# Two stacked transformer layers on eight cores: new step order, raw weights cut by ScalarE, PSUM banks from a list

## The chip, the cores and the metric

The kernel runs on the 8 cores of one Trainium2 chip, the same program on each, with 4 of the 32 sequences per core. The metric is the time of one execution in device microseconds, that of the slowest core. A profile shows one such execution on its slowest core. The engines are named as in the profile: PE (TensorE; PEld are its weight loads), DVE (VectorE), ACT (ScalarE), POOL (GpSimd) and SP (the queue that issues most DMAs).

## The reference

Two layers, each attention and then a feed-forward part, both behind a layer norm and with a residual; x is (32, 512, 256) in float32.

```python
x = x + L0_attn(layernorm(x))   # 16 heads of 16, one key and one value head for all; softmax(q k^T * scale) v, then w_out
x = x + L0_ffn(layernorm(x))    # (x / s_in) and (kernel / s_k) rounded to float8_e4m3fn, product, * (s_in * s_k), + bias
x = x + L1_attn(layernorm(x))   # 16 heads with own keys and values, causal, plus slope_h * (j - i)
x = x + L1_ffn(layernorm(x))    # x W + b + x (up_aux (lora_up (lora_down down_aux)))
```

## The kernel before

Layer 0 is `layer_mqa`, layer 1 is `layer_causal`. Work is cut into steps, and each step is a kind with a sequence number c (0 to 3 on a core) and an index k. The string `ORDER` lists all steps of both layers; a plus marks layer 1. `joint_order` turns the string into a list, and `in_order` hands it to each engine in turn: an engine does its share of each step, in the order of the list, and skips the others. Engines meet only at semaphores, so the place of a step in the string sets its place in each engine's queue and nothing between engines.

The steps of one sequence in layer 0: `load_x`, `stat1` and `norm1` give the normalised x; `xt` transposes it on PE (two blocks k), ACT copies it out of PSUM and `cut_x` splits it into an upper and a lower part of reduced precision (`DIRECT` names blocks of the first sequence that ACT and DVE write straight from PSUM, upper part and remainder). `qk`, `kv` and `v` are the projections. `split_qk`, `split_kv`, `load_q` and `load_k` bring queries and keys into the operand tiles, by DMA. For each head and each block of 128 queries, `max` is a score matmul whose rows DVE reduces to a maximum (L831). After 16 maxima `split` cuts them, `m` transposes them on PE, and `load_m` puts them by DMA under the queries as two more rows, so that `exp`, the transposed score matmul, already has the maximum subtracted when ACT takes its exponential (L606). `pv` multiplies with the values, `otr`, `ont`, `out` bring the result back to rows, with w_o. `norm2`, `over`, `exponent`, `magic`, `fp8`, `ft`, `ffn`, `finish` are the FP8 feed-forward part; `magic` and `fp8` are lines L768 to L779. Layer 1 is alike, with a causal mask.

The score tiles use 62 or 64 of the 128 rows of the array, heads 0 to 7 the first half, heads 8 to 15 the second. `warm` and `fill` are matmuls on an idle tile; the fillers lie in the second half. Which of the splits DVE does in place of POOL is a set, `ON_VECTOR`.

At the start SP loads x and the constants of layer 0. ACT issues the eight raw weights of layer 1 (`load_raw`), the last two being wo1T and W1T. The step `lora` multiplies the low-rank weights on PE with copies on ACT, and DVE adds the product to W1 and cuts it (`cut_whole_f`). The step `cut` lets POOL cut the other raw blocks of layer 1 into upper part and remainder (`cut_whole_weights`), and `park` stores all parts in DRAM, to be fetched when layer 0 has done with their space. The step `weights` is the scaling and cutting of layer 0's own weights: k = 0 on DVE (`first_weights`), k = 1 the FP8 scale of the kernel, begun on DVE and ended on POOL, where w_o is cut as well (`other_weights`). `m` of the first sequence waits for all of that (`late_weights`).

PSUM has 3 banks for `max` tiles, 4 for the other tiles and one for `pv`. Banks are given out in turn:

```python
n = slots[ring] % sizes[ring]
slots[ring] += 1
banks[L, kind, c, k] = n, last.get((ring, n))
```

The second value is the step that had the bank before; PE waits until that tile has been read (`wait_bank`).

## Time and profile before

| | |
|---|---|
| three runs | 524.92, 525.53, 525.98 us, median 525.53 |
| the profiled execution | 523.86 us |
| its span, first to last instruction, slowest core (core 5) | 522.0 us |
| spans of the eight cores | 513.0 to 522.0 us |
| mean granted clock of PE on that core | 0.951 of full speed |
| HBM read, written | 15.03 MB, 6.95 MB |

The span is what the rows further down divide; what lies between it and the execution's time is before the first and behind the last instruction. A granted clock of 1.00 is PE's upper level, 0.50 its lower one; a number between is a stretch that has some of both. PE's busy time counts a matmul from its start to a modelled end, so two tiles that run beside each other are counted once, and a busy PE is not a PE at its peak. The idle time in brackets in a timeline is that of the engine ahead of the row, with what ended it.

### The profile page before, as it was taken

Reading aid. Unit: us, or ns where it says so; the run is one execution under the profiler, and the core shown is the slowest. Engines: PE = TensorE matmul, PEld = TensorE weight load, DVE = VectorE, ACT = ScalarE, POOL = GpSimd, SP = SyncE. Lnnn points to the kernel's source line nnn. Section 1 sums busy time; section 2 is a strip of 40 time slices with the busy share of each in tenths; the row PEclk is TensorE's granted clock in tenths of the full one; section 3 lists DMA queues with packets and bytes.
Section 4 is the critical chain, followed back from the end, with each engine's and each line's share of the span. In section 5 each row is a group of like instructions: output and inputs, shape, how many; then the busy total and the mean of one; then the engine's idle time right before and its main releaser. Section 6 shows DMA issues by size and latency. Waiting matters only on the chain.

```text
span 522.0 us, 10511 instructions; the slowest of 8 cores (513.0 to 522.0 us)
## 1 busy us (share of the span) xinstructions
PE 493.8 (95%) x3558; PEld 280.4 (54%) x3558; DVE 402.9 (77%) x1120; ACT 303.5 (58%) x576; POOL 232.5 (45%) x275
## 2 busy tenths in 40 slices
...
GB/s 127 137 79 38 72 48 33 63 254 72 80 39 34 12 54 113 54 137 108 118 97 152 116 95 68 100 173 63 121 46 62 84 84 63 63 46 40 43 41 41
DMA packets 29965, 42.72 MB, mean 82 GB/s; under 512 B 3990, under 2 KB 18604, under 8 KB 29644
## 3 DMA queue, kind: packets, MB, share of 16 engines
...
q8 instruction: 29, 0.48, 0.5%
...
HBM read 15.03 MB, written 6.95 MB: 42 GB/s over the span
## 4 chain that ended last, share of the span: by engine, by line
PE 74%; DVE 12%; POOL 4%; DMA 3%; issue 3%; ACTq 2%; ACT 1%; SPq 0%; DVEq 0%; POOLq 0%
PE ps_pv L499 9%; PE ps_rest L1313 8%; PE ps_pv L1335 8%; PE ps_rest L478 7%; PE ps_rest L1345 6%; PE ps_max L465 6%; PE ps_max L1285 6%; DVE maxima L831 5%; PE ps_rest L1376 4%; PE ps_rest L557 2%; ACTq L1429 2%; PE ps_rest L1307 2%; DMA xin<-in_x 2%; PE ps_rest L536 2%; PE ps_rest L1361 2%
## 5 line engine op out<-in xcount | busy, mean ns | idle before, releaser
L831 DVE TENSOR_REDUCE maxima<-ps_max 128x1 f32<-128x512 f32 x256 | 160.8, 682 | 16.8 <-PE ps_max L465 16.3
L606 ACT ACTIVATE probs<-ps_rest 128x512 f32<-128x512 f32 x256 | 136.1, 605 | 28.6 <-PE ps_rest L478 25.0
L1669 DVE CUSTOM_DVE_ANT_0 ps_max<-ps_max,mask 128x512 f32<-128x512 f32 (+3 forms) x256 | 120.3, 516 | 34.9 <-PE ps_max L1285 33.8
L1448 ACT ACTIVATE probs<-ps_rest 128x512 f32<-128x512 f32 x160 | 86.2, 611 | 42.2 <-PE ps_rest L1313 38.3
L465 PE MATMUL ps_max<-k_op,q_op 62*128 62x512 f32 x256 | 103.5, 487 | 7.3 <-DVE maxima L831 6.0
L478 PE MATMUL ps_rest<-q_op,k_op 64*128 64x512 f32 x256 | 92.9, 449 | 0.0
L1285 PE MATMUL ps_max<-k_heads,q_op 62*128 62x512 f32 (+3 forms) x256 | 76.3, 375 | 3.9 <-DVE maxima L1669 3.5
L1313 PE MATMUL ps_rest<-q_op,k_heads 64*128 64x512 f32 (+3 forms) x256 | 74.2, 372 | 0.0
L499 PE MATMUL ps_pv<-probs,v_op 128*32 128x512 f32 x512 | 69.4, 613 | 0.0
L465 PEld LDWEIGHTS ps_max<-k_op,q_op 62*128 62x128 f32 x256 | 45.7, 197 | 40.7 <-DVE maxima L831 29.8
L478 PEld LDWEIGHTS ps_rest<-q_op,k_op 64*128 64x128 f32 x256 | 42.3, 187 | 41.3 <-ACT probs L606 22.0
L1285 PEld LDWEIGHTS ps_max<-k_heads,q_op 62*128 62x128 f32 x256 | 41.4, 186 | 26.5 <-DVE maxima L1669 17.0
L1313 PEld LDWEIGHTS ps_rest<-q_op,k_heads 64*128 64x128 f32 x256 | 40.7, 188 | 0.0
L1669 DVE DVE_READ_ACCUMULATOR2_ANT maxima<- 128x1 f32 x256 | 36.4, 142 | 0.0
L1579 POOL TENSOR_SCALAR neg_mean<-meanvar 128x2 f32<-128x2 f32 (+1 forms) x12 | 3.1, 262 | 65.3 <-DVE meanvar L1709 56.0
L1307 PE MATMUL ps_rest<-identb,maskb 64*128 64x128 bf16 x192 | 27.1, 221 | 0.4 <-ACT probs L1448 0.4
L1376 PE MATMUL ps_rest<-xT,w_qk 128*128 128x512 f32 x96 | 27.1, 423 | 0.0
L447 PE MATMUL ps_pv<-xo 64*128 64x512 bf16 x64 | 25.7, 553 | 0.0
L1643 POOL TENSOR_SCALAR o_cols<-o_half 128x512 fp32r<-128x512 f32 x10 | 6.2, 619 | 39.3 <-issue 25.3
L1608 POOL TENSOR_SCALAR qparts<-qf 128x512 fp32r<-128x512 f32 x14 | 8.9, 633 | 32.5 <-issue 22.1
L1335 PE MATMUL ps_pv<-probs,v_first 128*32 128x512 f32 (+3 forms) x256 | 23.2, 455 | 0.0
L724 POOL TENSOR_SCALAR kparts<-kvf 32x512 fp32r<-32x512 f32 x4 | 2.4, 609 | 43.1 <-ACT kvf L664 43.1
...
## 6 DMA issues: line engine op xcount, KB each, us to landing
...
```

Source lines behind the costliest of these rows:

```text
L465: pe.matmul(ps_max[:, bank("max", c, k), :], q_op[rows, cp, h % HALF, i * P:(i + 1) * P], k_op[rows, cp, :], start=True, stop=True).then_i ...
L478: pe.matmul(ps_rest[:, bank("exp", b, p), :], k_op[at:at + KB, par, T * P:(T + 1) * P], q_op[at:at + KB, par, s % HALF, :], start=True, st ...
L499: mm = pe.matmul(ps_pv[VW * j:VW * (j + 1), q0:q0 + nq], v_op[:, cp, T, 0, :], probs[:, (NT * n + T) % RING, j, 0:nq], start=(T == 0), sto ...
L606: act.activation(probs[:, n % RING, j, :], ps_rest[:, bank("exp", b, p), :], ACT.Exp).then_inc(ps_out["exp"], 1)
L831: dve.tensor_reduce(at, ps_max[:, bank("max", c, k), :], AX.X, ALU.max).then_inc(ps_out["max"], 1)
L1285: pe.matmul(ps_max[:, bank("max", c, k), 0:keys], q_op[rows, cp, h % HALF, i * P:(i + 1) * P], k_op[rows, cp, h % HALF, 0:keys], start=Tru ...
L1307: pe.matmul(blocks[:, 0:gap + 1:gap, queries], maskb[rows, half, :], identb[rows, at:at + HALF_ROWS].unsqueeze(1).to_broadcast([HALF_ROWS, ...
L1313: mm = pe.matmul(whole[:, block_at * P:block_at * P + nq], k_op[at:at + KB, par, head, T * P:(T + 1) * P], q_op[at:at + KB, par, head, q0: ...
L1335: mm = pe.matmul(ps_pv[VW * j:VW * (j + 1), q0:q0 + nq], v_op[cp][:, T, quad * QUAD + j, :], in_probs(len(GROUPS) * n + group, T, j), star ...
L1376: mm = pe.matmul(ps[:, :], w_qk[:, wp, kt, k * P:(k + 1) * P], xT[:, xp, kt, :], start=(n == 0), stop=(n == len(TERMS) - 1))
L1448: act.activation(probs[:, m % RING, row, :], ps_rest[:, bank("exp", b, p), :], ACT.Exp).then_inc(ps_out["exp"], 1)
L1669: dve.tensor_tensor_reduce(row, row, mask[:, S - keys:S], 1.0, LOWEST, ALU.add, ALU.max, at).then_inc(ps_out["max"], 1)
```

## The change

The order is a new string, with one step more. The engines' queues are rearranged throughout.

- `raw` is ahead of SP's first query load. In it SP issues W1T and wo1T, which ACT issued before, the two tables of layer 1, and the two masks, which were among the first constants. ACT keeps six raw loads and issues them after the step `xt`.
- `cut` on ACT: it writes the upper parts of w_qk, w_v and w_o of layer 1 (`upper_whole_weights`); POOL only subtracts (`lower_whole_weights`).
- `weights` has three indices. k = 0 is as before. In k = 1 ACT writes the upper part of layer 0's w_o and POOL the remainder. k = 2 is the FP8 scale, a later step of its own.
- `m` of the first sequence waits for the constants only, `exp` for the first step of `late_weights`, and `ffn` for all five.
- The first tiles of layer 1 wait for the masks on PE and DVE.
- Banks come from a written list of digits, `BANKS`, one for each tile.
- `ON_VECTOR` is changed: `split_qk` of layer 0 and one `fp8` go from DVE to POOL; some cuts of layer 1 go the other way.

ACT and SP at the start of the program, ahead of ACT's first copy out of PSUM. Here `probs` is the space in which the raw weights lie, `k_heads` that of the cut parts, L672 (L691) the upper parts of `xt` and the queries, and L410 (L422) the first query load. ACT before:

```order
L1429 DMA probs<-in_lora_downT 100x4
L1429 DMA probs<-in_down_aux 100x256
L1429 DMA probs<-in_lora_upT 4x50
L1429 DMA probs<-in_up_auxT 50x256
L1429 DMA probs<-in_wqk1T 128x2x512
L1429 DMA probs<-in_wv1T 128x2x256
L1429 DMA probs<-in_wo1T 128x2x256
L1429 DMA probs<-in_W1T 128x2x256
L672 ACTIVATE xT<-ps_rest 128x512 x2
L672 ACTIVATE qparts<-ps_rest 128x512
L664 ACTIVATE kvf<-ps_rest 32x512
```

ACT now:

```order
L691 ACTIVATE xT<-ps_rest 128x512 x2
L1459 DMA probs<-in_lora_downT 100x4
L1459 DMA probs<-in_down_aux 100x256
L1459 DMA probs<-in_lora_upT 4x50
L1459 DMA probs<-in_up_auxT 50x256
L1459 DMA probs<-in_wqk1T 128x2x512
L1459 DMA probs<-in_wv1T 128x2x256
L691 ACTIVATE qparts<-ps_rest 128x512
L678 ACTIVATE kvf<-ps_rest 32x512
L678 ACTIVATE qf<-ps_rest 128x512
L1465 ACTIVATE probs<-ps_pv 4x256
L1467 ACTIVATE probs<-ps_pv 50x256
```

The copies of the transposed x stand ahead of the loads, which are six and not eight. SP before:

```order
L364 DMA bias<-in_bias 128x256
L364 DMA identb<-in_identb 128x128
L364 DMA mask<-in_mask 128x512
L364 DMA maskb<-in_maskb 128x256
L410 DMA q_op<-qparts 16x4x512 x3
L389 DMA k_op<-kparts 16x512 x3
```

SP now:

```order
L376 DMA bias<-in_bias 128x256
L376 DMA identb<-in_identb 128x128
L1173 DMA probs<-in_W1T 128x2x256
L1173 DMA probs<-in_wo1T 128x2x256
L1174 DMA q_aux<-in_q_aux 16x1536
L1175 DMA k_aux<-in_k_aux 16x512
L1176 DMA mask<-in_mask 128x512
L1177 DMA maskb<-in_maskb 128x256
L422 DMA q_op<-qparts 16x4x512 x3
L401 DMA k_op<-kparts 16x512 x3
```

Six loads stand between the last constant and the first query load, where there were the masks alone.

PE from its first instruction to the lora product. L439 (L451) is a warm-up, L529 (L541) the transpose of x, L536 (L548) a query block, L544 (L556) keys and values, L1260 (L1289) the lora product. Before:

```order
L439 MATMUL ps_max<-xo 128x512 x27
L529 MATMUL ps_rest<-ident,xin 128x128 x4
L439 MATMUL ps_max<-xo 128x512 x2
L529 MATMUL ps_rest<-ident,xin 128x128 x4
L439 MATMUL ps_max<-xo 128x512 x3
L536 MATMUL ps_rest<-xT,w_qk 128x512 x6
L439 MATMUL ps_max<-xo 128x512 x2
L544 MATMUL ps_rest<-xT,w_v 32x512 x6
L536 MATMUL ps_rest<-xT,w_qk 128x512 x6
L439 MATMUL ps_max<-xo 128x512
L1260 MATMUL ps_pv<-probs 4x256
```

Now:

```order
L451 MATMUL ps_max<-xo 128x512 x23
L541 MATMUL ps_rest<-ident,xin 128x128 x8
L451 MATMUL ps_max<-xo 128x512 x11
L548 MATMUL ps_rest<-xT,w_qk 128x512 x6
L556 MATMUL ps_rest<-xT,w_v 32x512 x6
L548 MATMUL ps_rest<-xT,w_qk 128x512 x6
L1289 MATMUL ps_pv<-probs 4x256
L451 MATMUL ps_max<-xo 128x512 x2
```

The transposes follow each other, with 23 warm-ups ahead and 11 behind them.

DVE from some maxima of the first sequence on. L831 (L852) is the reduction of a maximum tile, L858 (L879) statistics, L842 (L863) the first half of `split`, L724 and L726 a split of queries or of x in two operations, and L819 to L824 (L840 to L845) the scale chain. Before, from the 13th maximum on:

```order
L831 TENSOR_REDUCE maxima<-ps_max 128x1 x2
L724 TENSOR_SCALAR qparts<-qf 128x512
L726 TENSOR_TENSOR qparts<-qf,qparts 128x512
L831 TENSOR_REDUCE maxima<-ps_max 128x1
L819 RECIPROCAL inverse<-scales 128x2
L820 TENSOR_TENSOR s_prod<-scales 128x1
L821 TENSOR_SCALAR z_0<-kern,inverse 128x512
L822 TENSOR_SCALAR magic_0<-z_0 128x512
L824 TENSOR_SCALAR magic_0<-magic_0 128x512
L831 TENSOR_REDUCE maxima<-ps_max 128x1 x5
L724 TENSOR_SCALAR xT<-x_cols 128x512
L726 TENSOR_TENSOR xT<-x_cols,xT 128x512
```

Now, from the first maximum on:

```order
L852 TENSOR_REDUCE maxima<-ps_max 128x1 x11
L879 BN_STATS stats<-xin 128x6 x2
L852 TENSOR_REDUCE maxima<-ps_max 128x1 x3
L879 BN_STATS stats<-xin 128x6 x2
L884 BN_AGGR meanvar<-stats 128x2 x4
L852 TENSOR_REDUCE maxima<-ps_max 128x1 x4
L863 TENSOR_REDUCE maxima<-maxima 128x16
L866 TENSOR_REDUCE maxima<-maxima 128x16
L852 TENSOR_REDUCE maxima<-ps_max 128x1 x3
L840 RECIPROCAL inverse<-scales 128x2
L841 TENSOR_TENSOR s_prod<-scales 128x1
L842 TENSOR_SCALAR z_0<-kern,inverse 128x512
```

The query split is gone from DVE, the first `split` stands behind 18 maxima (before: 24), ahead of the scale chain.

The diff, cut to its core:

```diff
 ORDER = """
-5*warm norm1 warm load_q load_k 3*warm split_kv zero warm load_x 3*warm load_q 4*warm load_q cut+ load_k load_x
...
+10*warm norm1 13*warm 2*xt 2*warm split_kv 7*warm raw+ warm load_q load_k load_q warm load_k load_x load_q load_m
+load_x load_q weights qk kv qk lora+ fill weights fill 2*warm max fill cut+ 3*max 2*fill load_m fill 2*max 3*fill
...
-ONCE = ({"weights": 2, ...
+ONCE = ({"weights": 3, ...
+BANKS = """
+01230012012012012012012012013102201201201213020112320011223001122031021023011220301122301201012203121012302102101230
...
-ON_VECTOR = {(0, "cut_x", 0, 1), (0, "fp8", 0, 2), (0, "fp8", 0, 3), (0, "magic", 0, 3), (0,
-             "norm1", 0, 0), (0, "norm2", 0, 3), (0, "split_qk", 0, 3), (0, "split_qk", 1, 0), (0,
-             "split_qk", 1, 2), (1, "cut_ont", 0, 2), (1, "cut_ont", 1, 2), (1, "cut_x", 1, 2), (1,
-             "norm2", 0, 3), (1, "norm2", 1, 3), (1, "split_qk", 0, 1), (1, "split_qk", 1, 2)}
+ON_VECTOR = {(0, "cut_ont", 0, 3), (0, "cut_x", 0, 1), (0, "fp8", 0, 3), (0, "magic", 0, 3), (0,
+             "norm1", 0, 0), (0, "norm2", 0, 3), (1, "cut_ont", 0, 2), (1, "cut_ont", 1, 2), (1,
+             "cut_x", 0, 2), (1, "cut_x", 0, 3), (1, "norm2", 0, 3), (1, "norm2", 1, 3), (1,
+             "split_qk", 0, 1), (1, "split_qk", 1, 0), (1, "split_qk", 1, 2), (1, "split_qk", 2, 0),
+             (1, "split_qk", 2, 2)}
...
-    slots = {"max": 0, "rest": 0}
-    sizes = {"max": MAX_BANKS, "rest": REST_BANKS}
+    places = iter(int(digit) for digit in "".join(BANKS.split()))
...
-            n = slots[ring] % sizes[ring]
-            slots[ring] += 1
+            n = next(places)
...
-    LATE_STEPS = 6
+    LATE_STEPS = 5
...
                 if c == 0 and k == 0:
-                    pe.wait_ge(late_weights, LATE_STEPS)
+                    pe.wait_ge(consts_in, N_CONSTS)
                 pe.wait_ge(m_split, c * NQUAD + k + 1)
...
             elif kind == "ffn":
+                if c == 0 and k == 0:
+                    pe.wait_ge(late_weights, LATE_STEPS)
...
                     act.wait_ge(parked["cut"], parked["cuts"])
-                    act.wait_ge(late_weights, LATE_STEPS)
+                    act.wait_ge(late_weights, 1)
...
+        def upper_w_o():
+
+            act.wait_ge(consts_in, N_CONSTS)
+            act.activation(w_o[:, 0, :, :].rearrange("p k n -> p (k n)"), whole_o, ACT.Copy).then_inc(wo_upper, 1)
...
-            pool.wait_ge(first_in, N_FIRST)
-            link(pool.tensor_scalar(hi, whole_o, 1.0, 0.0, ALU.mult, ALU.add))
+
+        def lower_w_o():
+
+            hi, lo = (w_o[:, r, :, :].rearrange("p k n -> p (k n)") for r in range(2))
+            pool.wait_ge(wo_upper, 1)
             link(pool.tensor_tensor(lo, whole_o, hi.bitcast(F32), ALU.subtract))
...
-        def load_raw_aux():
-
+        def load_raw_rest():
+
+            places = {"w_f": whole_f.rearrange("p (k n) -> p k n", k=KT), "w_o": whole_o.rearrange("p (k n) -> p k n", k=KT)}
+            for name, place in places.items():
+                sp.dma_start(place, consts[name]).then_inc(raw_in, 16)
             sp.dma_start(q_aux, consts["q_aux"]).then_inc(aux_raw, 16)
             sp.dma_start(k_aux, consts["k_aux"]).then_inc(aux_raw, 16)
+            sp.dma_start(mask[:, :], consts["mask"]).then_inc(aux_raw, 16)
+            sp.dma_start(maskb[:, :, :], consts["maskb"]).then_inc(aux_raw, 16)
...
+        def upper_whole_weights():
+
+            act.wait_ge(raw_in, 16 * 8)
+            for at, one in ((at_qk, whole_qk), (at_v, whole_v), (at_o, whole_o)):
+                act.activation(parts[:, 2 * at:2 * at + one.shape[1]], one, ACT.Copy).then_inc(parked["upper"], 1)
...
-        def cut_whole_weights():
-
-            pool.wait_ge(raw_in, 16 * 8)
+        def lower_whole_weights():
+
             for n, (at, one) in enumerate(((at_qk, whole_qk), (at_v, whole_v), (at_o, whole_o))):
-                cut_weight(pool, at, one, parked["cut"], 2 * n)
+                w = one.shape[1]
+                hi, lo = parts[:, 2 * at:2 * at + w], parts[:, 2 * at + w:2 * at + 2 * w]
+                pool.wait_ge(parked["upper"], n + 1)
+                pool.tensor_tensor(lo, one, hi.bitcast(F32), ALU.subtract).then_inc(parked["cut"], 1)
```

## Rows read from the trace of the kernel before

**Rows 1.** The page, busy us, share of the span and count of each engine

```profile
PE 493.8 (95%) x3558; PEld 280.4 (54%) x3558; DVE 402.9 (77%) x1120; ACT 303.5 (58%) x576; POOL 232.5 (45%) x275
```

**Rows 2.** Stretches: busy us of each engine, granted clock, DMA share, GB/s

```profile
18.00:21.00 3.00, 3.00 (x9) 1.51 (x8) 0.60 (x1) 0.60 (x1) 0.00 (x0) 0.50 0.12 41
...
60.00:63.00 3.00, 3.00 (x10) 1.11 (x11) 0.69 (x1) 0.06 (x1) 0.00 (x0) 0.60 0.61 132
...
84.00:87.00 3.00, 3.00 (x21) 1.40 (x22) 2.97 (x7) 2.64 (x5) 2.92 (x5) 1.00 0.03 8
```

**Rows 3.** Timeline of the start: start us, us, engine, line, operation, idle before

```profile
9.04 5.67 ACTq L1429 DMA_DIRECT2D probs<-in_W1T  x1
...
9.47 0.48 DVE L812 TENSOR_SCALAR probs<-probs,scales 128x512 f32<-128x512 f32 x1
...
9.71 0.63 PE L529 MATMUL ps_rest<-ident,xin 128*128 128x128 f32 x4 [0.95 <-DVE xin L718]
...
11.41 0.23 DVE L807 TENSOR_TENSOR w_v<-probs,w_v 128x64 fp32r<-128x64 f32 x1
...
14.76 1.09 ACT L672 ACTIVATE xT<-ps_rest 128x512 fp32r<-128x512 f32 x2 [12.54 <-issue]
...
15.39 1.29 DVE L882 TENSOR_TENSOR xT<-ps_rest,xT 128x512 fp32r<-128x512 f32 x2 [3.76 <-ACT xT L672]
...
16.83 2.90 PE L536 MATMUL ps_rest<-xT,w_qk 128*128 128x512 f32 x6 [4.98 <-DVE xT L882]
...
19.53 1.08 PE L439 MATMUL ps_max<-xo 128*128 128x512 bf16 x2
...
20.05 2.37 PE L544 MATMUL ps_rest<-xT,w_v 128*32 128x512 f32 x6
...
22.25 1.56 PE L536 MATMUL ps_rest<-xT,w_qk 128*128 128x512 f32 x6
...
30.24 1.87 DVE L831 TENSOR_REDUCE maxima<-ps_max 128x1 f32<-128x512 f32 x3
```

**Rows 4.** Timeline, DVE from its first maximum on, and PE's first exponential tile

```profile
41.44 0.42 DVE L724 TENSOR_SCALAR qparts<-qf 128x512 fp32r<-128x512 f32 x1
...
41.90 0.69 DVE L726 TENSOR_TENSOR qparts<-qf,qparts 128x512 fp32r<-128x512 f32 x1
...
58.05 2.67 DVE L831 TENSOR_REDUCE maxima<-ps_max 128x1 f32<-128x512 f32 x4 [1.60 <-PE ps_max L465]
...
63.28 1.29 DVE L831 TENSOR_REDUCE maxima<-ps_max 128x1 f32<-128x512 f32 x2 [2.56 <-PE ps_max L465]
...
63.32 0.62 PE L478 MATMUL ps_rest<-q_op,k_op 64*128 64x512 f32 x2
```

**Rows 5.** Timeline of PE near 72 us, maxima (L465) and exponentials (L478)

```profile
72.31 0.39 PE L478 MATMUL ps_rest<-q_op,k_op 64*128 64x512 f32 x1
72.31 0.39 PE L465 MATMUL ps_max<-k_op,q_op 62*128 62x512 f32 x1
...
72.54 0.39 PE L478 MATMUL ps_rest<-q_op,k_op 64*128 64x512 f32 x1
```

**Rows 6.** Lines 773 and 779 by engine: count, duration ns min/median/max, first and last start

```profile
L773 POOL TENSOR_TENSOR xq<-z,magic x2: 2367/2370/2373, 147.0 to 210.3; 128x1024 bf16<-128x1024 f32 x2
L773 DVE TENSOR_TENSOR xq<-z,magic x2: 1222/1428/1634, 265.5 to 318.9; 128x1024 bf16<-128x1024 f32 x2
...
L779 POOL TENSOR_TENSOR xq<-xq,xn x2: 2135/2189/2243, 150.6 to 214.0; 128x1024 bf16<-128x1024 bf16 x2
L779 DVE TENSOR_TENSOR xq<-xq,xn x2: 923/954/984, 268.6 to 320.9; 128x1024 bf16<-128x1024 bf16 x2
```

**Rows 7.** DMA issues up to 40 us: KB, us from issue to landing

```profile
maskb<-in_maskb SPq DMA_DIRECT2D x1, 64.0 KB, 13.8
```

**Rows 8.** Stretches in the change of layers, columns as in rows 2

```profile
310.00:315.00 5.00, 3.09 (x13) 2.87 (x13) 4.97 (x12) 1.54 (x3) 3.86 (x5) 0.65 0.16 19
315.00:320.00 5.00, 5.00 (x17) 2.28 (x17) 4.84 (x14) 0.60 (x1) 2.79 (x5) 0.50 0.78 111
```

More of the change, by code:

```diff
@@ new lines @@
+load_q exp split_qk+ 2*max+ exp stat1+ 2*pv exp max+ 2*exp ft exp 3*max+ exp pv ffn norm1+ 2*exp 2*max+ exp ffn pv
+max+ exp load_q 2*max+ exp load_m exp load_res exp max+ pv max+ exp 2*max+ 2*exp otr 2*pv split+ m+ max+ exp 2*max+
+xt+ exp 2*max+ send+ otr xt+ pv 3*max+ otr ont 2*max+ finish max+ ont cut_ont max+ qk+ max+ exp+ split_qk+ 2*max+
+finish out 2*exp+ load_m cut_x+ 2*max+ stat2 max+ qk+ exp+ stat1+ split+ max+ cut_x+ stat2 exp+ 2*max+ out exp+ max+
+cut_ont stat2 max+ exp+ stat2 exp+ stat1+ max+ qk+ max+ split_qk+ pv+ m+ stat1+ exp+ norm2 max+ first+ over max+
@@ L138 @@
+keep+ 2*norm2+ bias+ ft+ 4*keep+ load_res+ ft+ store+ keep+ ffn+ bias+ ffn+ 2*keep+ store+ 8*keep+ 2*store+ 7*keep+
 """
@@ L676, in body @@
                 upper_part(kind, k)
+            elif kind == "weights" and k == 1:
+                upper_w_o()
             elif kind == "exp":
```

170 lines of the change are left out of this document (88 added, 82 removed).

## The prediction

> **What bounds the kernel now.** I read the page's busy shares first, then the stretches (busy time of each engine, granted clock), then the timeline of the first 80 us, and last the rows of the places that the new order touches. TensorE has the largest busy share, 95% against DVE's 77% [rows 1]. From some 65 us on it is the bound with DVE right behind it: in 84 to 87 us PE is busy for all of its 3.00 us at full clock, DVE for 2.97 [rows 2]. The loss lies ahead of that. In 18 to 21 us the granted clock is 0.50, which is the 1.2 GHz level, and in 60 to 63 us it is 0.60, a mixture of the two levels [rows 2]. So the first 65 us are a chain, and the reader is to see in the timeline [rows 3] who holds it. ACT issues the raw weights of the second layer, and the last load keeps it from 9.04 to 14.71. The transposes of x start on PE at 9.71, but their copy waits for ACT until 14.76; DVE takes the lower part at 15.39, and the first real matmul starts at 16.83. PE idles for some 5 us ahead of it and then works at 1.2 GHz: six matmuls of the queries take 2.90, and those of the keys end at 22.42, while the second query block at 22.25 takes 1.56. The chain then runs over the lora product to DVE, which reduces its first maximum at 30.24.
>
> From there to the first exponential tile (63.32) DVE has the work [rows 4]: maxima, statistics, a query split of 0.42 and 0.69, the scale chain, a cut of x. It also waits, 1.60 and 2.56, for PE, which runs fillers and the keys of batch 1 at the low clock.
>
> **The change, part by part.** The head start first. W1T and wo1T leave ACT's queue for SP's, and ACT copies the transposed x before it issues anything. The two blocks of transposes take 0.63 each and now follow each other, so they end near 11.0. Two copies of 1.09 together follow them, the second ends near 11.55; DVE's second lower part (half of 1.29) ends near 12.2. In the new order DVE scales the weights only then: from 9.47 to 11.64 that took 2.17. First matmul: 12.2 + 2.2 = 14.4, so 2.4 earlier than 16.83. If PE keeps 2.4 GHz, the queries and keys (six matmuls of 512 columns each) take 2 x 1.56 and end at 17.5, against 22.42: 4.9 earlier. If it drops to 1.2 GHz, the 11 warm-ups that now stand between transposes and queries take up to 0.54 each (two took 1.08 at 19.53), hold PE until 16.9, and 0.1 is lost. I take **3.5**, nearer the upper end: four warm-ups fewer stand ahead of the transposes, so that the gap there grows from 0.95 to about 2, far from the 5 us after which the 0.50 was seen, and the gap behind them shrinks to under 1. Everything up to DVE's first maximum moves with it, if the raw weights have landed by the lora step, near 20 us.
>
> Between the first maximum and the first exponential tile DVE loses the query split, 0.42 + 0.69 = **1.1**; GpSimd gets it, and nothing waits for that half of the heads until the 33rd maximum. Of the waits, 1.60 + 2.56 = 4.2, part goes: they came from PE at the low clock with the keys of batch 1 ahead of the first exponential, and these keys now stand behind it. Ends 0 and 4.2, I take half, **2.1**, since the clock may stay low here. The first split stands behind 18 maxima, not 24. The first transpose of maxima waited for GpSimd's whole scale chain; the new order lets it wait for the constants alone. That gate cost nothing before, but would have held an earlier split, so it is the condition of the gain and no gain of its own. By the 17th exponential tile both orders have sent PE the same steps (46 maxima, 64 fillers, the same products); a head start there lasts, as PE is the bound from then on.
>
> The copies that ACT takes over (w_o and three raw blocks) lie where ACT has nothing else; GpSimd keeps only the subtractions, and with its second clearing behind them it is still done before the statistics of batch 1 are. I cost this at nothing; if that cover is gone, x of batch 1 is late next. The added waits for the masks, ahead of layer 1's first tile some 200 us later, cost nothing. In SP's queue the new step puts six loads (W1T, wo1T, two tables, two masks) ahead of the first query load, which by the estimate above is due near 17. I cost it at nothing and make it a rival.
>
> The rest of the order: tiles on different halves of the array run beside each other when they are neighbours. At 72.31 a maximum and an exponential tile start together and take 0.39 each, and the next starts at 72.54, 0.23 later [rows 5]. Counted in the orders, 327 such neighbours become 339; 12 x 0.23 = 2.8, less where DVE or ACT is the slower. Ends 0 and 2.8, I take **1.4**. PE's busy share is 95%, its weight loads' 54% [rows 1]. The Trainium skill (Trainium Kernel Development and Optimization, Best Practices) says that matmul busy time is a poor measure of how near PE is to its limit, and that the share of weight loads is a better one; by it this term would be 0 and the result 519.8 in place of 518.4. The list of banks lets PE take the bank that is read out first; after the start its waits for banks are short, and I count nothing for it.
>
> Against it: the FP8 step of batch 2 goes from DVE back to GpSimd. Its two wide operations take 2.37 and 2.19 there, 1.43 and 0.95 on DVE [rows 6]: 2.2 more in a chain on which PE waits, in order, at the transposes of the FFN, and the PE steps ahead of them hardly change in number. Ends 0 and 2.2 (with a low clock behind it, rival C); I take a loss of **1.0**. Other steps change between the two engines about evenly: nothing, within 3 us either way. The tail behind the last exponentials keeps its order.
>
> Sum: 3.5 + 1.1 + 2.1 + 1.4 - 1.0 = 7.1. The profiled execution took 523.86, so 516.8; the median of the runs lies 1.67 above it, which gives 518.4, and I say **518**.
>
> **The rivals.** *A, most of the head start is not there.* PE falls to 1.2 GHz at its longer gap ahead of the transposes, or ACT is held by one of its six remaining loads as it was by the last (5.67). Then the first term is 0 to 1 and the waits stay: 1 + 1.1 + 1.4 - 1.0 = 2.5 at most, 523 to 524.4. For it: in 60 to 63 us PE is busy throughout and still below full clock [rows 2], so work alone has not kept the clock up. Against it: the 0.50 was seen only behind a gap of 5 us.
>
> *B, slower: SP's queue.* The six loads hold the first query and key loads. The last mask took 13.8 from issue to landing [rows 7]. If the 0.83 MB that now stand ahead move at 41 GB/s, as in 18 to 21 us [rows 2], they take 20 us more, and the keys land near 34, where the first maximum on DVE was at 30.24. It decides when the keys land after 32 or so, beyond which the 1.1 and 1.4 don't cover it; at 34 I put it at 528, with a low clock behind the hole. Against it: the DMA engines are busy for 0.12 of 18 to 21 us, so that rate is one of lacking work. The Trainium skill (DMA: Bandwidth & Descriptors, Queues, rings and completion order) says that each engine consumes a ring's descriptors in order; by that rule the query load stands behind all six, and the result is the 528. No load behind these six is in the trace to show it.
>
> *C, no change.* The FP8 chain of batch 2 stalls PE by its 2.2 and the clock falls. Such a stall stands in the trace: in 310 to 315 us PE is busy 3.09 of 5.00 at 0.65, then 5.00 at 0.50 [rows 8]: 1.9 + 3.09 x 0.35 + 5 x 0.50 = 5.5. With the 2.2 that takes 7.7 from the 8.1 of the other terms: 525.1.
>
> **How the numbers follow.** Forecast 0.60, A 0.21, B 0.10, C 0.09. A measurement of this kernel can tell 0.2%, 1.05 us, from no change: 524.5 to 526.6 is "same". Faster: the forecast, A and a little of C, 0.82; same: the rest of C, 0.08; slower: B, 0.10. All upper ends together (4.9 + 1.1 + 4.2 + 2.8 = 13.0) give 512.5; other moves may add a little, so the range starts at 511.5. It ends at 524.4, with A inside, and leaves out B and most of C.
>
> **What would show it.** Right: ACT copies x near 11, the first query matmul stands near 14.4 at full clock, DVE's first maximum near 26.7, the first exponential tile near 56.6; from there the stretches look as before, some 7 us earlier. Wrong: a first maximum near 30 (A) or later (B, with the key load late); a hole with a low clock near 260 us (C); or a head start at 75 us that is gone at 300, which would mean that DVE or the DMAs, not PE, set the pace of layer 0.

## The result

The median went from 525.7 us to 518.48 us (four runs each; 514.63 to 520.98 now), a ratio of 0.9866 with a 95% interval of 0.9817 to 0.9914. The forecast was 518. The profiled execution took 520.98 us with a span of 519.2 on its slowest core; before it was 523.86 and 522.0. The number was met; the working behind it was not. Two of its terms had the wrong sign or were missing, and they nearly cancel. The profiled execution is the longest of the four: the stretches below account for 2.8 us of its span, not for the 7.2 of the medians. Ratios and their intervals leave out executions in which one die ran slower or that lie over 1.5% above the fastest of their kernel; of e12 these are 518.24 and 519.15, in which neither die was slower.

The page first, and the stretches of the slowest core (core 5); the columns are those of [rows 1, 2]:

```profile
PE 491.1 (95%) x3558; PEld 278.2 (54%) x3558; DVE 401.5 (77%) x1121; ACT 306.8 (59%) x580; POOL 231.5 (45%) x270
```

```profile
18.00:28.00 10.00, 2.19 (x10) 1.22 (x9) 0.48 (x1) 1.18 (x2) 1.87 (x2) 0.75 0.73 160
28.00:36.00 8.00, 7.14 (x16) 1.93 (x14) 2.13 (x3) 3.26 (x6) 4.19 (x3) 0.50 0.23 73
50.00:60.00 10.00, 9.95 (x41) 4.96 (x42) 9.55 (x18) 1.91 (x4) 7.30 (x9) 0.52 0.03 7
250.00:275.00 25.00, 25.00 (x172) 13.41 (x174) 17.24 (x55) 20.95 (x41) 21.92 (x23) 1.00 0.96 140
310.00:315.00 5.00, 3.30 (x21) 2.10 (x21) 4.82 (x11) 3.52 (x7) 4.64 (x8) 1.00 0.98 111
315.00:335.00 20.00, 19.45 (x127) 11.02 (x127) 12.42 (x49) 8.87 (x15) 7.31 (x7) 0.57 0.39 67
```

The shares are those of [rows 1] to within a point. The reader is to see two things in the windows. In 18 to 28 us PE is busy for 2.19 of 10, DVE for 0.48, while the DMAs are busy for 0.73; behind that hole the clock is 0.50, and at 50 to 60 still 0.52. And in 250 to 275, where rival C had its hole, PE is busy for all of 25.00.

The timeline of the start, to be held against [rows 3] (start, length, engine, line; in brackets the idle time ahead and what ended it):

```profile
11.42 0.60 ACT L691 ACTIVATE xT<-ps_rest 128x512 fp32r<-128x512 f32 x1 [9.20 <-PE ps_rest L541]
...
12.05 1.29 DVE L903 TENSOR_TENSOR xT<-ps_rest,xT 128x512 fp32r<-128x512 f32 x2 [1.51 <-ACT xT L691]
...
15.46 1.66 PE L548 MATMUL ps_rest<-xT,w_qk 128*128 128x512 f32 x6 [1.33 <-DVE w_v L828]
...
17.79 1.90 SPq L422 DMA_DIRECT2D q_op<-qparts  x3
...
21.28 1.80 SPq L401 DMA_DIRECT2D k_op<-kparts  x3
...
27.72 1.02 PE L1289 MATMUL ps_pv<-probs 100*4 100x256 f32 x2 [7.81 <-DMA probs<-in_wv1T]
...
33.80 0.69 DVE L1695 TENSOR_TENSOR probs<-ps_pv,probs 128x512 f32<-128x512 f32 x1 [15.32 <-PE ps_pv L1296]
...
35.75 1.64 DVE L1592 TENSOR_TENSOR k_heads<-probs,k_heads 128x512 fp32r<-128x512 f32 x1
...
37.30 4.28 DVE L852 TENSOR_REDUCE maxima<-ps_max 128x1 f32<-128x512 f32 x7
```

As forecast, ACT copies x near 11 (11.42), and the first query matmul stands at 15.46 and not at 16.83, at full clock (six in 1.66, not 2.90); 14.4 was forecast, and PE waits the last 1.33 for DVE's scaling of w_v. The matmuls of the keys end at 18.5, where they ended at 22.4. But this core was one of three. In the kernel before, the keys were done at 21.0 to 22.9 on cores 0, 3 and 5, and at 16.4 to 19.1 on the other five, where ACT's last load did not hold the copies as long; on core 1 PE had, in the kernel before:

```profile
12.90 1.64 PE L536 MATMUL ps_rest<-xT,w_qk 128*128 128x512 f32 x6 [1.13 <-DVE xT L882]
```

The median of the eight is 18.5 before and 18.5 now.

Then the gain of core 5 is lost: the low-rank product stands at 27.72, and PE has waited 7.81 us for it, on the raw loads. All eight raw loads count on one semaphore (`raw_in`), and PE waits for all of them; the name in the row, `in_wv1T`, is that of the load issued last and does not tell which one landed last. The product itself reads only the first four, which are small; a semaphore of their own was not tried. DVE takes the product at 33.80, cuts the weight, and reduces its first maximum at 37.30, where it was 30.24.

What PE waits for between 75 and 290 us, summed by releaser (us in total, times, longest), in the kernel before and in the changed one:

```profile
PE ps_max L465 <- DVE maxima L831: 4.0, 4, 2.0
PE ps_max L1285 <- DVE maxima L1669: 0.8, 2, 0.6
PE ps_rest L519 <- DVE o_rows L894: 0.7, 1, 0.7
```

```profile
PE ps_rest L1335 <- issue: 1.4, 1, 1.4
PE ps_max L477 <- DVE maxima L852: 0.4, 1, 0.4
```

The 4.0 us behind the maxima are 0.4 now. One new wait stands further on, in the change of layers (270 to 350 us, after):

```profile
PE ps_rest L1407 <- ACT v_op L1550: 2.8, 1, 2.8
PE ps_rest L1335 <- issue: 1.4, 1, 1.4
PE ps_rest L575 <- DVE xq L800: 1.4, 1, 1.4
```

Every core passes the same points in the program, so the span can be cut at them. The points, read from the traces of all eight cores, are DVE's first maximum, the 17th and the 256th (last) exponential tile of layer 0, the 65th of layer 1 (a tile is one matmul for exponentials on PE), and the end.

| stretch, us | before, core 5 | after, core 5 | difference | forecast | median of 8 cores, before and after |
|---|---|---|---|---|---|
| to DVE's first maximum | 30.2 | 37.3 | +7.1 | -3.5 | 28.8, 32.9 |
| to the 17th exponential tile | 43.7 | 37.2 | -6.5 | -3.2 | 43.0, 37.3 |
| to the 256th | 212.1 | 203.4 | -8.7 | -0.4 | 211.6, 203.6 |
| to the 65th of layer 1 | 69.1 | 74.6 | +5.5 | 0 | 68.3, 68.7 |
| to the end | 166.9 | 166.7 | -0.2 | 0 | 166.8, 166.5 |

The column sums to -2.8, the difference of the spans. The spans of the other cores differ by as much as 15 us (503.9 to 519.2; before 513.0 to 522.0): in the first stretch by 28.1 to 37.7, in the fourth by 65.6 to 74.6, in the third by only 203.4 to 204.8. The time is that of the slowest core, so it pays for the worst of them. A core in the middle of the eight gained more: the median span was 520.0 and is 510.8.

### The profile page after: what moved, and what is told of

Read it like the earlier page. It is cut to its first block, busy times and chain, and to the rows that moved or that the text cites. A ratio compares the mean times of both kernels' runs of the same rounds, so it can differ in the third digit from the quotient of the medians.

```text
span 519.2 us, 10511 instructions; the slowest of 8 cores (503.9 to 519.2 us)
## 1 busy us (share of the span) xinstructions
PE 491.1 (95%) x3558; PEld 278.2 (54%) x3558; DVE 401.5 (77%) x1121; ACT 306.8 (59%) x580; POOL 231.5 (45%) x270
## 4 chain that ended last, share of the span: by engine, by line
PE 77%; DVE 11%; issue 4%; DMA 3%; ACT 3%; POOL 2%; ACTq 1%; DVEq 0%; POOLq 0%
PE ps_pv L511 10%; PE ps_max L477 8%; PE ps_rest L490 8%; PE ps_rest L1344 8%; PE ps_pv L1366 7%; PE ps_rest L1376 6%; PE ps_max L1314 5%; PE ps_rest L1407 4%; DVE maxima L852 4%; PE ps_rest L569 3%; DMA probs<-in_wv1T 3%; PE ps_rest L1392 2%; PE ps_pv L459 2%; PE ps_rest L548 2%; PE ps_rest L1338 1%
## 5 line engine op out<-in xcount | busy, mean ns | idle before, releaser
L852 DVE TENSOR_REDUCE maxima<-ps_max 128x1 f32<-128x512 f32 x256 | 160.6, 681 | 13.1 <-PE ps_max L477 12.4
L620 ACT ACTIVATE probs<-ps_rest 128x512 f32<-128x512 f32 x256 | 135.9, 605 | 27.4 <-PE ps_rest L490 26.2
L1709 DVE CUSTOM_DVE_ANT_0 ps_max<-ps_max,mask 128x512 f32<-128x512 f32 (+3 forms) x256 | 120.9, 514 | 36.4 <-PE ps_max L1314 35.1
L477 PE MATMUL ps_max<-k_op,q_op 62*128 62x512 f32 x256 | 98.8, 472 | 2.4 <-DVE maxima L852 1.8
L490 PE MATMUL ps_rest<-q_op,k_op 64*128 64x512 f32 x256 | 91.1, 442 | 0.1
L1314 PE MATMUL ps_max<-k_heads,q_op 62*128 62x512 f32 (+3 forms) x256 | 79.3, 388 | 0.4 <-DVE maxima L1709 0.2
L1344 PE MATMUL ps_rest<-q_op,k_heads 64*128 64x512 f32 (+3 forms) x256 | 77.8, 385 | 0.0
L511 PE MATMUL ps_pv<-probs,v_op 128*32 128x512 f32 x512 | 68.2, 604 | 0.0
L477 PEld LDWEIGHTS ps_max<-k_op,q_op 62*128 62x128 f32 x256 | 44.1, 192 | 40.4 <-DVE maxima L852 31.1
L1314 PEld LDWEIGHTS ps_max<-k_heads,q_op 62*128 62x128 f32 x256 | 43.3, 195 | 24.8 <-DVE maxima L1709 15.0
L1344 PEld LDWEIGHTS ps_rest<-q_op,k_heads 64*128 64x128 f32 x256 | 42.7, 197 | 0.0
L1407 PE MATMUL ps_rest<-xT,w_qk 128*128 128x512 f32 x96 | 27.4, 424 | 2.8 <-ACT v_op L1550 2.8
L459 PE MATMUL ps_pv<-xo 64*128 64x512 bf16 x64 | 22.9, 495 | 0.9 <-DVE probs L1695 0.9
L1681 POOL TENSOR_SCALAR o_cols<-o_half 128x512 fp32r<-128x512 f32 x10 | 6.2, 620 | 37.1 <-issue 25.9
L1407 PEld LDWEIGHTS ps_rest<-xT,w_qk 128*128 128x128 f32 x96 | 17.7, 197 | 8.7 <-ACT v_op L1550 3.0
L1366 PE MATMUL ps_pv<-probs,v_op 128*32 128x512 f32 (+3 forms) x256 | 21.6, 440 | 0.4 <-ACT oT L1495 0.4
## 6 DMA issues: line engine op xcount, KB each, us to landing
w_parts<-k_heads SPq DMA_DIRECT2D x1, 2560.0 KB, 10.6
```

Of the source, the lines that this page charges most:

```text
L459: pe.matmul(ps_pv[:, :], idle[HALF_ROWS:P, BANK:BANK + P], idle[HALF_ROWS:P, 0:BANK], start=True, stop=True, skip_group_check=True).then_i ...
L477: pe.matmul(ps_max[:, bank("max", c, k), :], q_op[rows, cp, h % HALF, i * P:(i + 1) * P], k_op[rows, cp, :], start=True, stop=True).then_i ...
L490: pe.matmul(ps_rest[:, bank("exp", b, p), :], k_op[at:at + KB, par, T * P:(T + 1) * P], q_op[at:at + KB, par, s % HALF, :], start=True, st ...
L511: mm = pe.matmul(ps_pv[VW * j:VW * (j + 1), q0:q0 + nq], v_op[:, cp, T, 0, :], probs[:, (NT * n + T) % RING, j, 0:nq], start=(T == 0), sto ...
L620: act.activation(probs[:, n % RING, j, :], ps_rest[:, bank("exp", b, p), :], ACT.Exp).then_inc(ps_out["exp"], 1)
L852: dve.tensor_reduce(at, ps_max[:, bank("max", c, k), :], AX.X, ALU.max).then_inc(ps_out["max"], 1)
```

## The experiments

Three questions: who delays the start, where layer 0 won 8 us, and what holds the change of layers. Ratios are against the kernel before on the same chip, with their 95% interval. The stretches are medians of eight cores, as in the table above, and the first maximum has its span over the cores.

| run | time, us | ratio | first maximum | to 17th | to 256th | to 65th of layer 1 |
|---|---|---|---|---|---|---|
| changed kernel | 518.48 | 0.9866 (0.9817 to 0.9914) | 32.9 (28.1 to 37.7) | 37.3 | 203.6 | 68.7 |
| e1_lora_later | 524.26 | 0.9996 (0.9965 to 1.0028) | 28.8 (25.9 to 29.8) | 49.2 | 203.8 | 68.2 |
| e2_raw_first | 515.14 | 0.9856 (0.9807 to 0.9905) | 34.0 (28.3 to 37.1) | 37.1 | 203.5 | 67.2 |
| e3_clear_early | 519.77 | 0.9924 (0.9886 to 0.9963) | 33.6 (28.1 to 38.2) | 37.1 | 203.7 | 72.0 |
| e4_ring_banks | 518.81 | 0.9895 (0.9864 to 0.9925) | 33.5 (28.9 to 36.3) | 37.3 | 202.7 | 70.2 |
| e5_masks_late | 514.76 | 0.9780 (0.9722 to 0.9839) | 29.1 (27.4 to 33.3) | 37.2 | 203.5 | 67.8 |
| e6_ft_later | 520.98 | 0.9923 (0.9887 to 0.9960) | 33.6 (29.4 to 38.4) | 37.2 | 204.1 | 73.2 |
| e7_split_vector | 526.30 | 0.9998 (0.9964 to 1.0032) | 32.0 (27.1 to 36.3) | 37.9 | 210.0 | 70.9 |
| e8_before_split_pool | 524.52 | 0.9994 (0.9967 to 1.0020) | 29.9 (28.6 to 32.4) | 43.1 | 212.3 | 68.1 |
| e9_masks_raw | 518.88 | 0.9861 (0.9822 to 0.9901) | 30.8 (28.6 to 36.4) | 37.3 | 203.7 | 66.9 |
| e10_norm_vector | 522.70 | 0.9935 (0.9904 to 0.9965) | 30.6 (27.7 to 32.9) | 37.2 | 208.0 | 73.0 |
| e11_after_again | 517.96 | 0.9836 (0.9798 to 0.9873) | 32.0 (27.7 to 37.2) | 37.1 | 203.7 | 69.4 |
| e12_masks_again | 512.91 | 0.9728 (0.9686 to 0.9771) | 31.5 (27.6 to 33.8) | 37.2 | 203.7 | 69.7 |

### The start

**e1_lora_later.** The low-rank step moves behind eight maxima, without the warm-ups in it, so that PE does not stand in line for the raw weights.

```diff
-... qk lora+ fill weights fill 2*warm max fill cut+ 3*max 2*fill load_m fill 2*max 3*fill max fill 2*max 3*fill max 2*fill max ...
+... qk weights 2*warm 4*max load_m 4*max lora+ cut+ 3*fill max 4*fill max 2*fill 3*fill max 3*fill ...
-WARM, FILL, KEEP, LORA_WARM = 36, 64, 30, 2
+WARM, FILL, KEEP, LORA_WARM = 36, 64, 30, 0
```

> The low-rank step stands behind eight maximum tiles (with its four warm-ups left out), not ahead of the first. Theory 1 (PE stands in line behind raw loads that land late, and the keys have long been there): DVE's first maximum comes near 25 us on all eight cores, where the changed kernel has 28.1 to 37.7; the first exponential tile near 53 to 55 (53.2 to 63.1); the time falls from 518.5 to 510 to 514, and the spans of the cores come closer together. Theory 2 (the DMAs are the bound, and the keys are as late as the raw weights): the first maximum stays at 28 or later on most cores, and the time stays within 516 to 521.

The first maximum came at 25.9 to 29.8, between the two theories, and 1.3% was lost (a ratio of 0.9996, where the changed kernel has 0.9866). The wait went to the keys, and the chain of the product (PE, ACT, PE, ACT, PE, DVE) now stands among the maxima. On core 4, PE's wait, then DVE's timeline, then two windows:

```profile
PE ps_max L477 <- DMA k_op<-kparts: 4.2, 1, 4.2
```

```profile
25.90 4.87 DVE L852 TENSOR_REDUCE maxima<-ps_max 128x1 f32<-128x512 f32 x8 [6.83 <-PE ps_max L477]
34.96 0.69 DVE L1695 TENSOR_TENSOR probs<-ps_pv,probs 128x512 f32<-128x512 f32 x1 [4.19 <-PE ps_pv L1296]
...
38.04 0.68 DVE L852 TENSOR_REDUCE maxima<-ps_max 128x1 f32<-128x512 f32 x1
```

```profile
25.00:38.00 13.00, 11.12 (x24) 4.92 (x25) 7.84 (x11) 2.73 (x5) 4.18 (x3) 0.50 0.34 79
38.00:60.00 22.00, 22.00 (x78) 10.79 (x76) 16.70 (x35) 1.91 (x4) 16.90 (x18) 0.50 0.09 19
```

So the keys are late too: PE waits 4.2 us for them. And DVE has no maximum from 30.77 to 38.04, while the product passes through the engines; behind that PE is busy throughout at 0.50, and DVE for 16.70 of 22. In the changed kernel the product stands ahead of the first maximum, beside the wait for the keys. The place is better than the one tried; it only must not be late.

**e2_raw_first** has ACT issue its raw loads some 5 to 7 us earlier, ahead of the copies of x.

```diff
-... 13*warm 2*xt 2*warm split_kv 7*warm raw+ warm ...
+... 13*warm raw+ 2*xt 2*warm split_kv 8*warm ...
```

> The step of the raw loads stands ahead of the transposes of x, so that ACT issues its six loads some 4 us earlier, near 7.5 and not near 11.8. Theory 1 (the loads land late because they are issued late): the low-rank product starts near 20 to 22 on all cores (19.8 to 28.1 now), DVE's first maximum near 26 to 29, the time is 512 to 516. Theory 2 (ACT is held by a load, as before the change): the copies of x start at 13 to 15 and the first query matmul near 17, and nothing is gained: 517 to 521. Theory 3 (the rate at which the eight cores can load sets it, not the time of issue): the product still starts at 25 or later on some cores, the time is 517 to 520.

The product started at 20.0 to 27.5, at 25 or later on four cores. On cores 2, 5 and 7 PE waited 7.0, 6.2 and 7.8 us for the raw loads, as theory 3 has it: with ACT's loads issued earlier they are as late. On core 0 it did not wait for them; there a raw load held ACT for 6.01 us from 9.53 on, and the copies of x stood at 16.11, which is theory 2. The time lies in theory 1's range, but the ratio is that of the changed kernel (0.9856, 0.9866).

**e5_masks_late** takes 0.31 MB out of SP's queue ahead of the first query load.

```diff
         def load_raw_rest():
...
-            sp.dma_start(q_aux, consts["q_aux"]).then_inc(aux_raw, 16)
-            sp.dma_start(k_aux, consts["k_aux"]).then_inc(aux_raw, 16)
-            sp.dma_start(mask[:, :], consts["mask"]).then_inc(aux_raw, 16)
-            sp.dma_start(maskb[:, :, :], consts["maskb"]).then_inc(aux_raw, 16)
         def park():
+            sp.dma_start(q_aux, consts["q_aux"]).then_inc(aux_raw, 16)
...
             sp.wait_ge(parked["f_cut"], 3)
```

> The two tables and the two masks of layer 1 (0.31 MB on each core) leave the place ahead of the first query load and are issued with the parking of the weights, when layer 0 runs. Theory 1 (the first queries, keys and raw weights are late because SP's queue has these loads ahead of them): on the cores where the low-rank product now starts at 23 to 28 it starts at 20 to 23; the keys land near 25 on all; DVE's first maximum is at 28 to 31 on all cores (28.1 to 37.7 now), the time 511 to 515. Theory 2 (the raw weights themselves, 1.7 MB, or the loads of the other cores are the backlog): the spread stays, three or more cores still start the product after 24, the time is 517 to 520.

The first maximum is at 27.4 to 33.3, the product at 19.2 to 23.7, and at 23 or later on one core only; that core still waits for the raw loads (4.4 us), core 1 not at all:

```profile
PE ps_pv L1289 <- DMA probs<-in_wv1T: 4.4, 1, 4.4
```

```profile
PE ps_max L477 <- DVE maxima L852: 3.7, 3, 2.3
```

The ratio fell to 0.9780. Because chips differ, it was run again beside the changed kernel, on one chip:

> The changed kernel as it is, beside the others on the same chip. Of a chip alone the time should move by under 1 us: 517 to 520, ratio 0.984 to 0.99; the low-rank product starts after 22 on four to six of the eight cores.

> e5_masks_late once more, beside the changed kernel on the same chip. Theory 1 of e5: 2.5 to 5 us below e11_after_again, the product after 22 on at most three cores. If e5's gain was the chip's or chance: within 1.5 us of e11_after_again.

On one chip the changed kernel took 517.96 and this one 512.91, and the two intervals do not meet (0.9798 to 0.9873, 0.9686 to 0.9771). The six executions of each do overlap, 515.13 to 519.02 and 509.43 to 519.15; the last is the profiled one, whose stretches stand in the table. In e11 the product started after 22 on four cores, in e12 on three. This is theory 1 in the main, though two cores of e5 have their first maximum later than its 31 (31.7 and 33.3): without the 0.31 MB the product of the worst core starts at 23.7 and not at 28.1, in the second pair at 24.2 and not at 27.6. How these loads delay it is not shown, as they stand in SP's queue behind its two raw weights, and the six other raw loads in ACT's.

**e9_masks_raw** puts e2 and e5 together.

> e5_masks_late and e2_raw_first together: the tables and masks wait for the parking, and ACT issues its six raw loads ahead of the copies of x. Theory 1 (what is left of the spread in e5, products from 19.2 to 23.7, is the time of issue): the product starts at 19 to 21 on all cores, DVE's first maximum at 27 to 29.5, the time is 1 to 3 us below that of e5. Theory 2 (the time of issue costs nothing once the queue is short): within 1.5 us of e5.

Neither theory: 6 us above e12. The first query matmul came at 14.5 to 18.4, and on core 0 the product stood at 26.9, after a wait of 7.8 for the raw loads, of which wo1T was issued last there:

```profile
PE ps_pv L1289 <- DMA probs<-in_wo1T: 7.8, 1, 7.8
```

On that core SP took 3.29 and 3.88 us to issue W1T and wo1T, where it took 0.43 and 0.47 on core 0 of e12. So where ACT issues its raw loads earlier, SP's can be issued later. Why one core of eight is hit so much more than the others was not settled. Moving the two weights back to ACT's queue was not tried.

### Layer 0

**e4_ring_banks** gives the banks out in turn again.

```diff
-            n = next(places)
+            n = slots[ring] % sizes[ring]
+            slots[ring] += 1
```

> The banks are given out in turn, as before the change, the order of the steps being the new one. Theory 1 (as in the prediction: the list is worth nothing): 517.5 to 519.5, and the stretch from the 17th to the 256th exponential tile of layer 0 stays at 203.4 to 204.8 us. Theory 2 (the list is what shortened that stretch, from 211 to 212.8): it grows by 3 to 8 us, and the time is 522 to 526.

Theory 1: the stretch is 202.7 us, not longer than with the list.

**e7_split_vector** puts three query splits of layer 0 back on DVE.

```diff
-ON_VECTOR = {(0, "cut_ont", 0, 3), ...
+ON_VECTOR = {(0, "cut_ont", 0, 3), ... (0, "split_qk", 0, 3), (0, "split_qk", 1, 0), (0, "split_qk", 1, 2)}
```

> The changed kernel with the three query splits of layer 0 back on DVE. Theory 1 (a DVE operation of two tensors beside a long one of POOL takes 2.5 us in place of 0.7, and PE then waits for the maxima; that is the stall near 150 of the kernel before): such a stall of 1 to 2 us is there again in the middle of layer 0, the stretch from the 17th to the 256th exponential tile grows by 2 to 5 us from 203.6, the time is 520 to 524. Theory 2 (the order, not the engine, took the stalls away): the stretch stays within 1 us, only the start loses about 1.1 us, the time is 518 to 520.

Theory 1, with more than expected: the stretch is 210.0, 6.4 us longer, and the whole gain of the change is gone (0.9998). The three engines near the new stall, on core 3:

```profile
144.14 2.37 POOL L785 TENSOR_TENSOR z<-z,magic 128x1024 f32<-128x1024 f32 x1 [1.54 <-DVE magic L891]
...
144.33 1.88 DVE L848 TENSOR_REDUCE maxima<-ps_max 128x1 f32<-128x512 f32 x3
...
146.58 2.41 POOL L790 TENSOR_TENSOR xq<-z,magic 128x1024 bf16<-128x1024 f32 x1
...
146.83 2.71 DVE L743 TENSOR_TENSOR qparts<-qf,qparts 128x512 fp32r<-128x512 f32 x1
...
149.74 0.42 DVE L911 TENSOR_TENSOR o_rows<-ps_rest,recip 128x256 f32<-128x256 f32 x1
...
150.22 0.66 PE L527 MATMUL ps_rest<-ident,oT 128*128 128x128 f32 x4 [3.59 <-DVE o_rows L911]
```

The subtraction on DVE (L743) takes 2.71 us where [rows 4] has 0.69. It starts 0.25 after an operation of POOL on two tensors (L790), which runs to 148.99, and ends 0.55 behind it; three maxima at 144.33, beside the POOL operation ahead of that one, take 0.63 each as elsewhere. Behind the subtraction DVE has the quotients (L911) that PE waits for, 3.59 us. The kernel before shows the same pair at its stall near 150:

```profile
150.92 2.50 DVE L726 TENSOR_TENSOR qparts<-qf,qparts 128x512 fp32r<-128x512 f32 x1
```

```profile
150.63 2.24 POOL L779 TENSOR_TENSOR xq<-xq,xn 128x1024 bf16<-128x1024 bf16 x1
```

The Trainium skill (SBUF — State Buffer, Who interferes with whom) says that DVE and GpSimd share a pair of ports which one of them holds for a whole instruction, that a DVE operation with two inputs in SBUF contends for it with a GpSimd operation that reads SBUF, and that reductions do not. The rows agree: 2.71 and 2.50 beside such an operation, 0.69 with none of that length beside it, and no change in the maxima.

**e8_before_split_pool** moves one of the three, the one at 150.92, in the kernel before.

```diff
-... "norm1", 0, 0), (0, "norm2", 0, 3), (0, "split_qk", 0, 3), (0, "split_qk", 1, 0), (0,
-             "split_qk", 1, 2), (1, "cut_ont", 0, 2), ...
+... "norm1", 0, 0), (0, "norm2", 0, 3), (0, "split_qk", 0, 3), (0, "split_qk", 1, 0), (1, "cut_ont", 0, 2), ...
```

> The kernel before with one of these splits, the second of the third sequence, on POOL in place of DVE. Theory 1: the stall of 1.5 us near 150 goes on all cores, and with it the dip of the clock behind it where there was one; the stretch from the 17th to the 256th exponential tile falls from 211.6 to 208.5 to 210, the time by 1.5 to 3 us (ratio 0.994 to 0.997). Theory 2 (PE finds the next wait): the stall is there or 1 us further on, the stretch stays at 211 to 212.

Theory 2. PE passes the old place and waits for the FP8 values, whose POOL chain has the split ahead of it now:

```profile
153.19 1.01 PE L560 MATMUL ps_rest<-identb,xq 128*128 128x128 bf16 x8 [1.74 <-POOL xq L776]
```

In the old order the split costs PE 1.5 to 1.7 us on either engine. So it is not the engine by itself that gained; the 6.4 us of e7 belong to the engine in the new order, where neither wait stands.

**What the stretch consists of.** From the 17th to the 256th exponential tile on core 5, and two windows behind the stalls at 154 and 208, in the kernel before:

```profile
73.90:286.00 212.10, 206.22 (x1354) 98.62 (x1350) 182.72 (x385) 160.46 (x308) 102.03 (x116) 0.98 0.43 90
154.00:160.00 6.00, 5.92 (x37) 2.62 (x37) 5.03 (x11) 3.50 (x7) 3.12 (x3) 0.72 0.88 129
208.00:214.00 6.00, 5.64 (x25) 2.18 (x25) 4.85 (x10) 3.63 (x8) 5.67 (x4) 0.72 0.57 146
```

In the changed kernel:

```profile
74.50:277.90 203.40, 201.80 (x1352) 97.76 (x1348) 177.16 (x377) 160.18 (x308) 106.78 (x118) 1.00 0.43 90
```

PE idled for 5.9 us and idles for 1.6, which is 4.3 less. Behind the two stalls the granted clock was 0.72 over 6 us, so each cost about another 1.7 (an estimate, 6.00 x 0.28); now the clock is 1.00 throughout. Together that is 7.7 of the 8.7 us that this core gained. The clock fell behind the stall at 208 on all eight cores, behind that at 154 on four. In e7 core 3 shows the same: 3.59 of stall, and then 0.65 in 150 to 156 us and 0.78 in 156 to 162.

### The change of layers

**e3_clear_early**: POOL clears the values ahead of the last FP8 scaling, as before the change.

```diff
-... first+ over max+ stat1+ exp+ exponent max+ pv+ split_qk+ send+ v+ 2*max+ clear+ v+ ...
+... first+ clear+ over max+ stat1+ exp+ exponent max+ pv+ split_qk+ send+ v+ 2*max+ v+ ...
```

> In POOL's queue the second clearing of the values of layer 1 stands ahead of the scaling of the last FP8 step, as before the change, and not behind two splits. Theory 1 (the stall of 2.8 us near 300, where PE waits for copies that wait for this clearing, is one loss of the change, with the low clock behind it): the stall goes on all cores, the stretch from the first to the 65th exponential tile of layer 1 falls from 56 to 65 us to 52 to 57, the time to 513 to 516.5. Theory 2 (the FP8 step of the last sequence is late next): PE waits there for 1.4 or more instead, and the time stays at 517 to 520.

**e6_ft_later**: with that, the FP8 transposes and the first FP8 product some steps later, and the list of banks written anew for this order.

```diff
-... 3*exp+ ft xt+ max+ exp+ 2*max+ split+ pv+ ffn split_qk+ max+ exp+ 2*max+ m+ ...
+... 3*exp+ xt+ max+ exp+ 2*max+ split+ ft pv+ split_qk+ max+ exp+ ffn 2*max+ m+ ...
```

> The clearing as in e3_clear_early, and the transposes of the last FP8 step, with its first product, three to six steps later in the order. Theory 1 (in the change of layers PE waited first for the clearing, and with that moved for the FP8 values; there is no third wait of this size behind them): both stalls (2.8, or 3.0) go, the granted clock stays up behind them, and the stretch from the last exponential tile of layer 0 to the 65th of layer 1 falls from 65.6 to 74.6 us to 62 to 67; the time is 512 to 516. Theory 2 (another wait comes in their place, the queries of the next sequence or PSUM banks): the stretch stays at 66 or more in the median, the time at 517 to 520.

Both are theory 2. What PE waits for most there on core 5, in e3 and in e6:

```profile
PE ps_rest L575 <- DVE xq L800: 3.0, 1, 3.0
```

```profile
PE ps_rest L1400 <- POOL xin L1632: 3.4, 1, 3.4
```

2.8 for the clearing, then 3.0 for the FP8 values, then 3.4 for a normalised x from POOL. Each cure shows the next wait of the same size, and the stretch grew to 72.0 and 73.2.

**e10_norm_vector** was to relieve POOL: with e5's move and e6's, the FP8 transposes two places further on still, a norm of layer 1 on DVE.

```diff
+ON_VECTOR = {(0, "cut_ont", 0, 3), ... (1, "norm1", 0, 1)}
```

> e5_masks_late with e6_ft_later's moves (the FP8 transposes two places further on), and the first norm of layer 1 of the second sequence on DVE in place of POOL, where it took 4.2 us beside DVE's FP8 operations. Theory 1 (POOL's queue is what PE waits for in the change of layers, whichever step stands at its end): the stall of 2.8 to 3.4 near 300 falls under 1.5 us, the stretch from the last exponential tile of layer 0 to the 65th of layer 1 to 62 to 67 us (67.8 in e5, 73.2 in e6), the time to 509 to 513. Theory 2 (DVE, which gets 1.5 us of work there, or another step holds PE as long): the stretch stays at 66 to 73, the time at 514 to 518.

A miss, and of its own making: the x that PE waits for near 310 is that of the third sequence, and the run moved the norm of the second. The wait of 3.4 stayed, a new one of 2.3 for DVE's maxima came near 265 on every core, and the end of layer 0 took 4.3 us longer (208.0, 203.7). It tells nothing for or against POOL as the bound there; that stays open.

## Why the prediction came out right, and where its steps failed

- **The head start, 3.5: failed in sign.** On core 5 its first half held: ACT's copies, the order of transposes and warm-ups, the queries at full clock. But it was read from the slowest core alone; over the eight cores the keys are done no earlier than before (18.5 and 18.5). And it rested on the condition that the raw weights have landed by the low-rank step near 20 us. They had on two of eight cores; on core 5 PE waited 7.81 us for them, and the chain behind it ran at the lower clock (0.50); the first exponential tile came at 62.6, not 56.6. The step that failed is "In SP's queue ... I cost it at nothing": e5 takes the tables and masks out, and the worst core's first maximum comes 4.4 us earlier (37.7, 33.3; in the second pair 3.4, 37.2 and 33.8), of the 10.6 by which core 5 missed its 26.7. The rest stays open. That is rival B's place, though what held PE were the raw loads and not the keys, which land near the same time (e1). Its price of 528 was not seen, since the other stretches gave more back. Rival A's two causes cost nothing: at the gap ahead of the transposes the clock stayed up on core 5 (2.01) and fell on cores 0, 3 and 6 (2.5 to 3.3 us; 0.57 to 0.61 in 11 to 15 us), where the warm-ups took it and the queries ran in 1.65 to 1.73; and none of ACT's loads held the copies. The rule that B cited from the Trainium skill (DMA: Bandwidth & Descriptors, Queues, rings and completion order) has each engine take a ring's descriptors in order. The delay that B drew from it did not come: on core 5 the first query load, issued at 17.79, landed after 4.1 us, while the second mask, issued ahead of it at 12.54, took 10.6.
- **First maximum to first exponentials, 1.1 + 2.1: right, too small.** The stretch fell by 5.7 in the median. DVE's waits for PE went from 4.8 us to 1.0 in it, 3.8 of the bound of 4.2 and not half. One operation of the scale chain took 0.43, where it had been 2.41 beside POOL's clearing of the values (1.80 from 44.73 on); the prediction had no term for that.
- **Pairs, 1.4: nothing seen.** From the 17th to the 65th tile of layer 0 both kernels take the same (35.3 before, 35.5 now, medians), and from the 65th of layer 1 to the end too (166.8, 166.5); in the stretch between the two, stalls and clock leave at most 1.0 of layer 0's gain on core 5. By the rule of the Trainium skill (Trainium Kernel Development and Optimization, Best Practices) that was weighed there this term was 0; the share of weight loads, 54% in both pages, agrees.
- **FP8 step of batch 2, -1.0: nothing.** PE has no hole in 250 to 275 (25.00 of 25.00). Rival C fell with it.
- **"Other steps change between the two engines about evenly: nothing, within 3 us either way": the step that was missing.** Layer 0 won 8.0 us from its 17th tile on. Two stalls of PE in the trace of before, 1.51 ahead of 154 and 1.95 ahead of 208, are among the 4.0 us above; the prediction never priced them, nor the lower clock behind them. In the new order the splits' engine decides 6.4 us of this stretch (e7). The other 1.6 were not divided further.
- **The change of layers, 0: right in the median, 5.5 off on the slowest core.** The stall of 2.8 for the clearing takes the place of 2.3 for the maxima [rows 8], the same 2.8 or 2.9 on all eight cores. What differs is the clock behind it: 0.57 in 315 to 335 on core 5, where core 2 has

```profile
315.00:335.00 20.00, 18.96 (x181) 11.65 (x181) 16.88 (x68) 14.75 (x29) 9.14 (x9) 1.00 0.45 88
```

The stretch takes 65.6 to 74.6 us for the same work, and the clock is the whole of that spread. On core 5 and on core 7, the longest and the shortest, from the 256th tile to the 65th:

```profile
277.90:352.50 74.60, 68.33 (x490) 43.50 (x489) 58.41 (x203) 36.31 (x66) 30.95 (x33) 0.84 0.58 102
```

```profile
274.60:340.20 65.60, 59.90 (x489) 39.35 (x489) 55.35 (x203) 35.10 (x65) 30.64 (x33) 0.97 0.68 116
```

Span times clock is 62.7 and 63.6 us (an estimate of the time at full clock). Cores 5 and 6, the two longest, have one wait more, the 1.4 for the FP8 values some 5 us behind the start of the matmul that waited 2.8. Why the clock stays low longer on some of the other cores was not settled.

In sum, on core 5, a start 7.1 us worse, a middle 15.2 better and a change of layers 5.5 worse stand where a start 3.5 better and a middle 3.6 better were forecast. That they add up to a median near the forecast is luck.
